# Two feed-forward blocks around causal pooling: the rank-16 product in one whole matmul per tile, squares later in the queue, additions and normalisation on the vector engine

### Which function is being tuned?

```python
def _bitlinear(x, w):                       # ternary weights, one scale per output row
    scale = clip(mean(abs(w), axis=1, keepdims=True), 1e-5, None)
    return x @ (clip(round(w / scale), -1, 1) * scale).T

def ffn(x, fast_b, w_fc, w_proj, u, v, gate):
    h = _bitlinear(x, w_fc) + gate * (x @ v.T @ fast_b.T @ u.T)
    r = maximum(h, 0.0)
    return _bitlinear(r * r, w_proj)

def attn(x, W1, b1, w2, b2, Wc, bc):        # cumulative pooling over the tokens
    s = tanh(x @ W1.T + b1) @ w2.T + b2
    e = exp(s - max(s))
    ctx = cumsum(e * x) / cumsum(e)
    return tanh(concat(ctx, x) @ Wc.T + bc)

x = x + 0.5 * ffn(layernorm(x), ...)        # phase A; x is 8 x 1024 x 256, hidden 1024, rank 16
x = x + attn(layernorm(x), ...)             # phases B and C
x = x + 0.5 * ffn(layernorm(x), ...)        # phase D
```

### What was edited?

- `U z` (L1052): `z` now holds its rounded part on 64 partitions and its rest on the other 64, `U` alternates the two parts of `u` in every tile, and each tile has one matmul over all 128 rows, right behind its four up matmuls: 256 whole ones in place of 128 pairs of half height.
- Squares: ACT takes each tile's relu at once (0.2 of a slot behind the matmuls) and both its squares later (1.3); three `r` buffers in place of two. DVE makes no square any more, only the subtraction.
- The additions of 128x512 (after each group, `base`, and after the gate) go from POOL to DVE.
- The normalisation (four of 128x256 a group) goes from ACT to DVE.
- At the start, ternary weights come from two comparisons on DVE (`w < -s/2`, then `(w > s/2) - that`) in place of ACT's absolute value and sign; for the second weights POOL makes the first comparison. The first tile of tokens is fetched first on ACT's queue, and the first up tile waits for half of the first weights and of `U`.
- All slots are laid out anew.

```diff
-UP, DOWN = 0.0, 0.6
-RELU, SQUARE, RELU_ODD, SQUARE_ODD = 1.0, 1.3, 0.2, 0.65
+UP, RELU, SQUARE, DOWN = 0.0, 0.2, 1.3, 0.6
...
-        -31.6: [("fetch", "A", 0, 0)],
-        -31.3: [("load", "A", 1, 1), ("signs", "A", 0, 0)],
-        -28.3: [("stats", "A", 0, 0)],
-        -22.9: [("factors", "A", 0, 0)],
...
+        -31.9: [("load", "A", 1, 1)],
+        -29.3: [("load", "A", 1, 0)],
+        -19.3: [("stats", "A", 0, 0)],
+        -17.9: [("factors", "A", 0, 0)],
+        -16.3: [("norm", "A", 0, 0)],
+        -15.6: [("signs", "A", 0, 0), ("signs", "A", 0, 1)],
+        -15.3: [("factors", "A", 0, 1)],
+        -14.6: [("turn", "A", 0, 0)],
         -14.3: [("signs", "A", 0, 2)],
...
-        about = dict(group=g, tile=HT * g + j, j=j, evens=HT // 2 * g + j // 2)
-
+        about = dict(group=g, tile=HT * g + j, j=j, kind=phase, half=half, batch=b)
         at.setdefault(s + UP, []).insert(0, Step("up", **about))
-        at.setdefault(s + (RELU, RELU_ODD)[j % 2], []).insert(0, Step("relu", **about))
-        at.setdefault(s + (SQUARE, SQUARE_ODD)[j % 2], []).append(Step("square", **about))
+        at.setdefault(s + RELU, []).append(Step("relu", **about))
+        at.setdefault(s + SQUARE, []).append(Step("square", **about))
         at.setdefault(s + LAG + DOWN, []).append(Step("down", **about))
     for s, todo in sorted(at.items()):
...
-            if n < 4:
-                q, k = n // 2, n % 2
+            if n in (2, 5):
+                q = n // 3
+                return [u_nat[:, 4 * q + m, :] for m in range(4)], U[:, q * 512:(q + 1) * 512]
+            if n < 6:
+                q, k = n // 3, n % 3
                 return [fc_in[:, 4 * q + m, k * P:(k + 1) * P] for m in range(4)], fcT[:, k, q * 512:(q + 1) * 512]
-            if n < 6:
-                q = n - 4
...
-        BLOCK_BANK = [0, 1, 2, 3, 6, 7, 6, 2, 3] + [6] * 5
-        UP_BLOCKS, DOWN_BLOCKS, ALL_BLOCKS = 6, 10, 14
+        BLOCK_BANK = [2, 3, 6] * 3 + [2] + [6] * 4
+        UP_BLOCKS, DOWN_BLOCKS, ALL_BLOCKS = (3, 6), 10, 14
...
-                    if s.name == "stats":
+                    if s.name == "signs" and s.number == 2:
+                        pool.wait_ge(proj_low_done, 1)
+                        for t in range(KT):
+                            last = nc.gpsimd.tensor_scalar(proj_below[:, t, :], proj_in[:, t, :],
+                                                           proj_low[:, t:t + 1], None, ALU.is_lt)
+                        last.then_inc(proj_below_done, 1)
+                    elif s.name == "stats":
...
-                    elif s.name == "add":
-                        g = s.group
-                        for h in range(2):
-                            wait(pool, landed, 2 * g + h + 1)
-                            here = tokens(s)[:, 2 * h:2 * h + 2, :]
-                            nc.gpsimd.tensor_tensor(here, here, ffn[h][:, :, :], ALU.add).then_inc(added, 1)
...
-            fetch(act, ("fc1",))
+            act.dma_start(X[0][0][:, :, :], x[0].rearrange("(p c) d -> p c d", p=P)[:, 0:GC, :])\
+                .then_inc(x_loaded[0][0], 16)
+            fetch(act, ("v", "fast_b", "gate", "u"))
 
             def do(steps):
                 for s in steps:
-                    if s.name == "signs" and s.number < 2:
-                        n = s.number
-                        rows = fc_in[:, n * HT // 2:(n + 1) * HT // 2, :]
-                        act.wait_ge(loaded[f"fc{n}"], 16)
-                        nc.scalar.activation(fc_abs[n][:, :, :], rows, ACT.Abs)
-                        nc.scalar.activation(fc_sign[n][:, :, :], rows, ACT.Sign).then_inc(signs_read, 1)
...
-                    elif s.name == "norm":
-                        q, src = s.prep, tokens(s)
-                        wait(act, shift_done, q + 1)
-                        if q >= 2:
-                            wait(act, turned, 2 * (q - 1))
-                        for c in range(GC):
-                            last = nc.scalar.activation(xn[q % 2][:, c, :], src[:, c, :], ACT.Identity,
-                                                        scale=rstd[q % 2][:, c:c + 1],
-                                                        bias=shift[q % 2][:, c:c + 1])
-                        last.then_inc(xn_ready, 1)
...
-                        wait(act, zl_done, s.group)
-                        nc.scalar.activation(zh[:, :], work[s.bank][:, :], ACT.Copy)\
+                        nc.scalar.activation(zt[s.group % 2][:, :], work[s.bank][:, :], ACT.Copy)\
                             .then_inc(zh_done, 1)
                     elif s.name == "relu":
                         t = s.tile
                         wait(act, up_done, t + 1)
-                        if s.j % 2 == 0 and (t >= 2):
-
-                            wait(act, sq_done, s.evens)
-                        nc.scalar.activation(r[t % 2][:, :], work[s.bank][:, :], ACT.Relu,
+                        wait(act, sq_done, t - 2)
+                        nc.scalar.activation(r[t % 3][:, :], work[s.bank][:, :], ACT.Relu,
                                              scale=fc_scale[:, s.j:s.j + 1]).then_inc(relu_done, 1)
-                        if t >= 4:
-                            wait(act, down_done, 2 * (t - 3))
+                    elif s.name == "square":
+                        t = s.tile
                         wait(act, relu_done, t + 1)
-                        nc.scalar.activation(r2h[t % 4][:, :], r[t % 2][:, :], ACT.Square)\
-                            .then_inc(r2h_done, 1)
-                        if s.j % 2:
-
-                            wait(act, r2l_done, t - 1)
-                            nc.scalar.activation(sq[t % 2][:, :], r[t % 2][:, :], ACT.Square)\
-                                .then_inc(act_sq_done, 1)
+                        if t >= R2:
+                            wait(act, down_done, 2 * (t - R2 + 1))
+                        nc.scalar.activation(r2h[t % R2][:, :], r[t % 3][:, :], ACT.Square).then_inc(r2h_done, 1)
+                        wait(act, r2l_done, t - 1)
+                        nc.scalar.activation(sq[t % 2][:, :], r[t % 3][:, :], ACT.Square).then_inc(sq_done, 1)
...
                         dve.wait_ge(loaded[f"fc{n}"], 16)
-                        then(nc.vector.tensor_reduce(fc_sum[:, t0:t1], fc_in[:, t0:t1, :], AX_X, ALU.add,
-                                                     apply_absolute_value=True))
+                        if n == 0:
+                            then(nc.vector.tensor_reduce(fc_sum[:, t0:t1], fc_in[:, t0:t1, :], AX_X, ALU.add,
+                                                         apply_absolute_value=True))
+                        else:
+                            dve.wait_ge(sums_done, 1)
                         then(nc.vector.tensor_scalar(fc_scale[:, t0:t1], fc_sum[:, t0:t1], 1.0 / D, EPS,
                                                      ALU.mult, ALU.max))
+                        nc.vector.tensor_scalar(fc_half[:, t0:t1], fc_scale[:, t0:t1], 0.5, None, ALU.mult)
+                        then(nc.vector.tensor_scalar(fc_low[:, t0:t1], fc_scale[:, t0:t1], -0.5, None, ALU.mult))
+                        for t in range(t0, t1):
+                            last = nc.vector.tensor_scalar(fc_below[n][:, t - t0, :], fc_in[:, t, :],
+                                                           fc_low[:, t:t + 1], None, ALU.is_lt)
+                        last.then_inc(below_done, 1)
                         nc.vector.reciprocal(fc_inv[:, t0:t1], fc_scale[:, t0:t1])
-                        then(nc.vector.tensor_scalar(fc_half[:, t0:t1], fc_scale[:, t0:t1], 0.5, None, ALU.mult))
-                        dve.wait_ge(signs_read, n + 1)
+                        dve.wait_ge(below_done, n + 1)
                         for t in range(t0, t1):
-                            last = nc.vector.scalar_tensor_tensor(fc_in[:, t, :], fc_abs[n][:, t - t0, :],
-                                                                  fc_half[:, t:t + 1], fc_sign[n][:, t - t0, :],
-                                                                  ALU.is_gt, ALU.mult)
+                            last = nc.vector.scalar_tensor_tensor(fc_in[:, t, :], fc_in[:, t, :], fc_half[:, t:t + 1],
+                                                                  fc_below[n][:, t - t0, :], ALU.is_gt, ALU.subtract)
                         last.then_inc(signs_done, 1)
...
+                        t0, t1 = (s.number - 1) * HT // 2, s.number * HT // 2
...
+                    elif s.name == "norm":
+                        q, src = s.prep, tokens(s)
+                        wait(dve, shift_done, q + 1)
+                        if q >= 2:
+                            wait(dve, turned, 2 * (q - 1))
+                        for c in range(GC):
+                            last = nc.vector.tensor_scalar(xn[q % 2][:, c, :], src[:, c, :], rstd[q % 2][:, c:c + 1],
```

(170 more changed lines are left out.)

229 lines of the change are left out of this document (75 added, 154 removed), and 128 rows, old and new, of the table SLOTS.

### Where does the old version spend its time?

One profiled execution on the slowest core, in us unless ns is written; L12 is line 12 of the kernel. 1 busy time (PEld: TensorE's weight loads), 2 busy tenths in 40 slices (PEclk: granted clock), 3 DMA queues, 4 the chain that ended last, 5 costly groups with the idle time before them and its releaser, 6 DMA issues.

```text
span 837.9 us, 13710 instructions
## 1 busy us (share of the span) xinstructions
PE 792.1 (95%) x4700; PEld 646.5 (77%) x4700; DVE 663.2 (79%) x1458; ACT 609.0 (73%) x1083; POOL 290.0 (35%) x329
## 2 busy tenths in 40 slices
PE   3999998999899999999999998999989999999996
PEld 2788787888788877888778887888877888777775
DVE  6678777995898859987788867889589878977854
ACT  6878576876787667886688866886679776766774
POOL 1123223440632406323154413524162532532512
PEclk9999999999999999999999999999999999999999
DMA  7210000000010000200002000020000000000001
GB/s 238 74 51 1 1 2 1 1 2 1 26 46 31 1 0 27 77 1 1 0 27 76 1 2 1 26 76 2 1 26 2 26 1 1 26 26 1 26 25 51
DMA packets 8612, 21.00 MB, mean 25 GB/s; under 512 B 2256, under 2 KB 3936, under 8 KB 8544
## 3 DMA queue, kind: packets, MB, share of 16 engines
q1 hardware_dynamic: 8016, 19.62, 6.8%
q10 hardware_dynamic: 528, 0.52, 0.2%
HBM read 11.75 MB, written 8.39 MB: 24 GB/s over the span
## 4 chain that ended last, share of the span: by engine, by line
PE 71%; DVE 14%; issue 6%; ACT 6%; POOL 1%; DMA 1%; SPq 0%; DVEq 0%; POOLq 0%; ACTq 0%
PE bank L1063 22%; PE bank L1044 21%; PE bank L1097 11%; PE bank L1052 5%; PE bank L1082 5%; PE bank L1022 4%; PE bank L1034 3%; DVE sq L877 3%; DVE bn L851 3%; DVE r2l L883 2%; ACT r L704 2%; DVE fc_in L973 1%; DVE ffn L894 1%; ACT r2h L709 1%; ACT xn L684 1%
## 5 line engine op out<-in xcount | busy, mean ns | idle before, releaser
L1063 PE MATMUL bank<-projT,r2h 128*128 128x256 f32 x1024 | 263.5, 291 | 11.2 <-DVE r2l L883 7.4
L704 ACT ACTIVATE r<-bank,fc_scale 128x512 f32<-128x512 f32 x256 | 173.8, 679 | 133.1 <-PE bank L1052 133.0
L1063 PE MATMUL bank<-projT,r2l 128*128 128x256 f32 x1024 | 253.9, 281 | 0.0
L883 DVE TENSOR_TENSOR r2l<-sq,r2h 128x512 fp32r<-128x512 f32 x256 | 195.1, 776 | 35.4 <-ACT sq L714 20.6
L1063 PEld LDWEIGHTS bank<-projT,r2h 128*128 128x128 f32 x1024 | 193.4, 189 | 34.2 <-issue 14.3
L1044 PE MATMUL bank<-xh,fcT 128*128 128x512 f32 x512 | 204.4, 399 | 1.6 <-ACT r L704 1.6
L1044 PE MATMUL bank<-xl,fcT 128*128 128x512 f32 x512 | 202.6, 396 | 0.0
L1063 PEld LDWEIGHTS bank<-projT,r2l 128*128 128x128 f32 x1024 | 193.6, 189 | 6.4
L709 ACT ACTIVATE r2h<-r 128x512 fp32r<-128x512 f32 x256 | 162.0, 633 | 24.1 <-ACT r L704 1.1
L877 DVE TENSOR_TENSOR sq<-r 128x512 f32<-128x512 f32 x128 | 104.7, 818 | 42.7 <-ACT r L704 42.2
L632 POOL TENSOR_TENSOR X<-X,ffn 128x512 f32<-128x512 f32 x64 | 88.5, 1404 | 112.4 <-DVE ffn L894 112.4
(11 more groups left out here) (123 smaller groups left out, 1133.2 us busy)
## 6 DMA issues: line engine op xcount, KB each, us to landing
X<-in_L_attn_x_dram SPq DMA_DIRECT2D x16, 512.0 KB, 5.8
out_dram<-X SPq DMA_DIRECT2D x16, 512.0 KB, 2.6
proj_in<-in_L_ffn_w_proj_dram SPq DMA_DIRECT2D x1, 1024.0 KB, 8.5
fc_in<-in_L_ffn_w_fc_dram ACTq DMA_DIRECT2D x1, 512.0 KB, 5.5
fc_in<-in_L_ffn_w_fc_dram SPq DMA_DIRECT2D x1, 512.0 KB, 4.7
X<-in_L_attn_Wc_dram SPq DMA_DIRECT2D x1, 512.0 KB, 3.7
W_in<-in_L_attn_W_dram SPq DMA_DIRECT2D x1, 256.0 KB, 8.7
b1b<-in_L_attn_b_dram SPq DMA_DIRECT2D x1, 128.0 KB, 8.2
```

Of the source, the lines that this page charges most:

```text
L704: nc.scalar.activation(r[t % 2][:, :], work[s.bank][:, :], ACT.Relu, scale=fc_scale[:, s.j:s.j + 1]).then_inc(relu_done, 1)
L883: nc.vector.tensor_tensor(r2l[t % 4][:, :], sq[t % 2][:, :], r2h[t % 4][:, :].bitcast(F32), ALU.subtract)\
L1063: last = nc.tensor.matmul(acc[c // 2][:, (c % 2) * D:(c % 2 + 1) * D], half[t % 4][:, c * P:(c + 1) * P], projT[:, s.j, :], start=(s.j == ...
```

### How fast was the old version?

| | |
|---|---|
| device time, median of 3 runs | 841.88 us (840.86 to 842.37) |
| the profiled execution's own time | 839.67 us |
| its span | 837.9 us |
| PE busy | 792.1 us, 95% |
| DVE busy | 663.2 us, 79% |
| ACT busy | 609.0 us, 73% |
| POOL busy | 290.0 us, 35% |
| PE busy in the first 25 us | 10.9 us |
| PE busy in the last 6 us of the span | 0.0 us (POOL 2.5 us) |
| mean granted PE clock | 0.994 of full speed |

### What did the forecast say?

PE was taken to bound the kernel in its steady part, busy 97.39 of 100 us. The terms 841.9 - 20 + 3 - 2 - 1 were written as 820 us, with a range of 811 to 835.

### What happened to the run time?

The kernel now needs 2.6% less time.

The kernel after took 819.27 us (median of 4 runs, 818.9 to 820.74) against 841.37 us of the kernel before beside it; the ratio is 0.974, 95% interval 0.9723 to 0.9756. The forecast was 820 us. The span fell from 837.9 to 817.2 us, by 20.7 us. The first rows are from the page of the kernel after, the last from its windows, with the columns of the earlier trace rows.

The account below looks back on a forecast made before the run.

Parts of the forecast that it names:

- The main cause: PE's product: a half-height pair costs about 0.63 us, two whole matmuls 0.47; about 20 us saved over 128 pairs.
- PE sets the pace: Steady part: PE bounds the kernel, busy 97.39 of 100 us, so the 20 us saved lie all on its path.
- DVE's load: DVE loses 104.7 us of squares, gains additions about as dear and at most 92 us of normalisation: near 750 us.
- 3 us of extra waits: DVE's queue is in order and PE waits for it more often: 3 us taken back.
- ACT's load: ACT gets lighter by about 20 us.
- The start: First 25 us, PE busy only 10.9: waiting for half the weights should give 2 us back.
- The end: Last additions on DVE in place of POOL's 2.5 us: about 1 us less.
- The rival of 850 us: DVE sets the pace in most batches, waits grow 4 us a batch, PE's saving is lost: 850 us; slower given 0.06.

Follow-up runs that it names:

- control with moved steps: The kernel after with the relu of even tiles moved to slot 1.0 and a few other steps moved, whole matmuls kept: 853.45 us, ratio 1.0152.

### Why was the prediction right, and where its sum was not?

**The main cause.** The low-rank product costs PE less when it is one whole matmul of 128 rows per tile than when it is a pair of 64 rows per two tiles. I had read 0.63 us a pair against 0.47 us for two whole ones, from the distances between starts, which makes 20 us over 128 pairs. The traces give 80.0 us before and 61.5 us after, 18.5 us less, of a span that got 20.7 us shorter. Two pairs of kernels show it apart from the rest: with only this changed, the kernel before went from 840.6 to 828.1 us, its product from 80.0 to 60.6 us; and two versions of the new kernel that differ in nothing else took 872.1 us with pairs and 853.5 us with whole matmuls (product 78.8 and 61.3 us), although the one with whole matmuls spent 10 us more at the low level of the clock. The pair looked cheap by busy time (503 ns for two, in which both run at once). Its price stands around it: the matmul ahead is followed after 0.33 us, not 0.23, the next starts 0.43 us behind the pair, and the one after that again late by 0.1 us. The Trainium skill says under "Key Properties" of "TensorEngine Tiling (Array Packing)" that changing the tiling mode drains TensorE. The longer distances ahead of and behind the pair agree with that; no run changes the mode alone.

**PE sets the pace: only in part.** I took PE's saving to pass into the time whole. With only the product changed, 19.4 us went off the product and 12.5 off the time; 6.8 us turned into waits. The old order had `z` ready one tile too late (PE waited 8.7 us for it, 0.4 before), and the clock stood at its low level for 17.1 us in place of 6.8, which I estimate at 4 to 5 us of the 6.8. The reverse holds too: when three small tiles were placed so that the large ones lay in SBUF as in the kernel before, PE's ordinary matmuls stood 9.7 us further apart in all, and the time rose by 2.6 us only. At 98% busy, PE still has waits in which such time is taken up.

**DVE's load and 3 us of extra waits: wrong in both.** I forecast 750 us of DVE work and got 657.0 (663.2 before). I had priced an addition like a square at 818 ns and the normalisation at 481 ns an operation, 92 us in all. An addition took 682 ns. The 818 was a mean taken while POOL worked on SBUF: with the additions put back on POOL, most of DVE's subtractions kept their 0.69 us, and a few that met an addition of POOL took up to 1.67. The mean rose from 685 to 743 ns, and it was 776 in the kernel before, where POOL was busy 290 us. The normalisation took 408 ns an operation, 66.2 us in all, for another reason: the row that I used reads PSUM, and such an operation takes 480 ns in the kernel after as well. The waits behind the first 45 us are 37.5 us, against 38.9 before, where I had added 3 us; of the 38.9 about 3 us are the low clock, by the same estimate. ACT's load fell by 52 us (609.0 to 557.0) where I had said 20, which entered no term.

Putting the additions back on POOL and nothing else raised the time from 819.3 to 840.2 us. So this part of the change was a condition of the gain, and not the load that I took it for. The Trainium skill says under "SBUF: two separate sides" of "SBUF — State Buffer" that DVE and GpSimd (POOL) share one port pair, which some of their operations hold as an exclusive lock, while PE never waits on anyone at its own port. The run agrees on both counts: every long subtraction had met a running addition of POOL and ended 0.55 us behind its end, and PE's 256-column matmuls kept their distance of 0.116 us.

**The start: wrong in sign.** I expected 2 us back, as half the weights suffice for the first tile. The waits of the first 45 us rose from 20.7 to 28.0 us. I had read what the first tile needs, and not what stands ahead of it in DVE's queue: the making of V kept DVE idle from 7.9 to 13.0 us. It waited for small transfers fetched behind the tokens (PE's first matmul on them started at 10.83 us, 7.49 before) and for a table load of ACT (1.28 us) behind them. The two comparisons and the normalisation had come to DVE too. With V made behind the normalisation and the ternary weights the first up matmul started at 23.74 us in place of 26.45, and the run took 817.3 us, a difference of 2 us to the 819.3 that is not clear of the noise. What is left of the 7 us (the wait of 2.54 us for `z`, behind two statistics steps, the matmuls 0.43 us apart, and the table load) was read from the trace and not tried apart.

**The end: right.** What follows the last matmul went from 6.4 to 5.7 us, for the 1 us forecast, and it was 6.4 us again with the additions back on POOL.

**What was not in the sum.** Ordinary matmuls stand 1 to 2% closer (mean 115.8 ns against 118.2 for 256 columns), 7.6 us over the kernel. This is the place of the tiles in SBUF: with the large tiles back at the addresses of the kernel before, by three small tiles alone, the distances were back at 118.1 ns. Why a place matters stays open; no run parts the moving operand from the weights.

**The sum.** My terms, 841.9 - 20 + 3 - 2 - 1, make 821.9 us, and not the 820 that I wrote. By the starts of PE's matmuls in the two profiled executions the product gave 18.5 us for the 20, the waits behind the start fell by 1.4 us for the 3 added, the start lost 7.3 us for the 2 gained, the end gave 0.7 us for the 1, and the closer matmuls gave 7.6 us for nothing. So the total came so near 819.3 because the misses met: what was lost at the start, beyond the 2 us hoped for, was won back in distances and in waits that did not come. That part is luck. The rival of 850 us, DVE in command of most batches, did not come, as DVE's load stayed at 657.0 us; but DVE's share of the chain of work that ended last rose from 14% to 35%. No run puts the squares or the normalisation alone back, so what these two moves are worth is not known.

### What carries over to other kernels?

Price a matmul by the distance between the starts of its neighbours, not by its own busy time: a pair of 64-row matmuls between 128-row ones cost 0.145 us more than two whole ones (0.625 against 0.48), here 18.5 us of 838. Price a moved operation by how long it takes without the neighbour that it will no longer have, from a row that reads the same memory, and look for what stands ahead of it in its new queue. A saving on the busiest engine arrives whole only if its inputs come sooner as well: the same matmuls gave 12.5 us in the old order of steps, and 21 us of the new order's time hung on which engine made the additions.

### What did the runs show of the hardware that was not expected?

- The place of tiles in SBUF changes the distance between PE's matmuls. One small unused tile of 4 bytes a partition added and two (32 and 8 bytes) laid out behind the large ones changed the mean of 256-column matmuls from 115.8 to 118.1 ns and that of 512-column ones from 230.9 to 232.7 ns, on the same instructions: about 2 ns a matmul at either size, 9.7 us over the kernel. It is not the same for all: those of 512 columns with `fcT` and `xl` went from 229.0 to 232.9 ns, those with `Wch` and `xnTl` stayed at 233.4, and the whole product went down, from 233.4 to 231.3.
- After a pair of 64-row matmuls not only the next matmul starts late; the distance behind that one too is longer by 0.1 us (0.34 for 512 columns, where 0.23 is usual).
- POOL's additions raised the mean of DVE's subtractions by 8% (685 to 743 ns, two SBUF inputs) and that of its normalisations by 12% (408 to 457 ns, one SBUF tile and two scalars), while DVE's operations that read PSUM kept theirs (680 and 682 ns), and so did its statistics. The rise comes from few operations, which waited for an addition already running: the longest subtraction took 1672 ns, the median stayed at 691.
- Waits of PE cost more than their own length. In the control with moved steps PE waited 1.90 us for a relu at 256 to 258 us, and from 259.5 us the granted clock was 0.50 for 3.4 us, with 512-column matmuls 0.43 us apart in place of 0.23.
